# Between causal attention and block D: last shifts turned inside the value products of group 6, one D tile projected before those of group 7, VectorE copies D's first input

**Trace summary.** One profiled execution on the slowest core, in us unless ns is written; L12 is line 12 of the kernel. 1 busy time (PEld: TensorE's weight loads), 2 busy tenths in 40 slices (PEclk: granted clock), 3 DMA queues, 4 the chain that ended last, 5 costly groups with the idle time before them and its releaser, 6 DMA issues.

```text
span 715.1 us, 13153 instructions
## 1 busy us (share of the span) xinstructions
PE 583.7 (82%) x4796; PEld 338.3 (47%) x4796; DVE 506.4 (71%) x946; ACT 471.2 (66%) x1150; POOL 262.0 (37%) x345
## 2 busy tenths in 40 slices
PE   7569997577698998898787878877789889677985
PEld 3322224145345665566553434333567553356763
DVE  6786243965789888987788677179974659985563
ACT  5448997766286887786255556467677649668752
POOL 6013004401188997786355324000354200045400
PEclk9879998889955555557699988799799999989998
DMA  8600000000000000000000000000000000000001
GB/s 304 196 1 1 1 1 2 0 0 1 0 1 2 1 1 1 1 2 2 0 2 1 2 1 1 1 1 0 1 2 4 1 0 0 1 3 2 2 1 30
DMA packets 9347, 10.27 MB, mean 14 GB/s; under 512 B 2906, under 2 KB 8004, under 8 KB 9156
## 3 DMA queue, kind: packets, MB, share of 16 engines
q1 hardware_dynamic: 9284, 9.43, 4.0%
HBM read 8.91 MB, written 0.52 MB: 13 GB/s over the span
## 4 chain that ended last, share of the span: by engine, by line
PE 44%; DVE 37%; ACT 10%; issue 6%; POOL 1%; DMA 1%; DVEq 0%; ACTq 0%; POOLq 0%
PE ps L1819 6%; PE ps L1652 4%; PE ps L1806 3%; PE ps L2002 3%; ACT arena L697 3%; DVE s_nmB L1276 3%; PE ps L1723 3%; DVE s_dss L1442 2%; PE ps L1695 2%; PE ps L1949 2%; DVE s_nmD L1552 2%; PE ps L2281 2%; PE ps L2271 2%; DVE arena L1470 2%; DVE staged L1468 2%
## 5 line engine op out<-in xcount | busy, mean ns | idle before, releaser
L491 POOL TENSOR_SCALAR arena<-arena,s_rB,s_zpu 128x512 uint8<-128x512 f32 x128 | 113.6, 926 | 33.3 <-DVE s_rB L1210 33.1
L735 ACT ACTIVATE arena<-ps,s_nmB 128x512 f32<-128x512 f32 x128 | 86.6, 683 | 31.2 <-DVE s_nmB L1276 30.7
L1276 DVE TENSOR_REDUCE s_nmB<-ps 128x2 f32<-128x1024 f32 x64 | 77.4, 1218 | 9.2 <-PE ps L1806 9.0
L1658 PE MATMUL ps<-ones 128*128 128x512 f16 x164 | 49.3, 455 | 20.8 <-ACT s_rn L688 3.6
L697 ACT ACTIVATE arena<-ps 128x1024 f32<-128x1024 f32 x64 | 60.9, 1026 | 6.5 <-PE ps L1707 6.5
L1819 PE MATMUL ps<-cst,arena 128*128 128x128 f32 x256 | 60.8, 417 | 0.3 <-ACT arena L727 0.3
L1346 DVE TENSOR_REDUCE s_nmx<-ps 128x2 f32<-128x1024 f32 (+1 forms) x64 | 49.6, 819 | 11.8 <-PE ps L1928 11.3
L1819 PEld LDWEIGHTS ps<-cst,arena 128*128 128x128 f32 x256 | 48.9, 218 | 14.1 <-issue 7.2
L1806 PE MATMUL ps<-staged 8*128 8x512 f16 x128 | 44.4, 591 | 9.7 <-ACT arena L735 8.9
L562 POOL COPY arena<-arena 64x512 f32<-64x512 f32 x16 | 11.6, 723 | 95.9 <-PE ps L2147 93.7
L1552 DVE TENSOR_REDUCE s_nmD<-ps 128x4 f32<-128x512 f32 x32 | 22.1, 690 | 30.8 <-PE ps L2185 28.2
(11 more groups left out here) (375 smaller groups left out, 1530.9 us busy)
## 6 DMA issues: line engine op xcount, KB each, us to landing
w_d<-in_wqkv SPq DMA_DIRECT2D x2, 768.0 KB
vec<-in_vec SPq DMA_DIRECT2D x1, 1200.0 KB, 10.3
vec<-in_vec SPq DMA_DIRECT2D x1, 960.0 KB, 8.3
w_h<-in_w SPq DMA_DIRECT2D x2, 341.0 KB
x_tok<-in_x SPq DMA_DIRECT2D x1, 512.0 KB, 4.0
arena<-in_w_f SPq DMA_DIRECT2D x2, 256.0 KB, 7.8
rope<-in_rope SPq DMA_DIRECT2D x1, 512.0 KB, 9.0
w_do<-in_wo SPq DMA_DIRECT2D x2, 256.0 KB
```

What stands on the lines that cost most here:

```text
L491: nc.gpsimd.tensor_scalar(u8[:, n % 4, j // 2, :, 2 * (j % 2)], prob[:, n % 2, j * 512:j * 512 + 512], sm("rB", 8)[:, c:c + 1], sm("zpu", ...
L735: nc.scalar.activation(prob[:, n % 2, j * 512:j * 512 + 512], ps[:, j, :], ACT.Exp, bias=sm("nmB", 8)[:, c:c + 1], accum_out=sm("sumB", 8) ...
L1276: free(V.tensor_reduce(sm("nmB", 8)[:, c:c + 2], ps[:, 2 * half:2 * half + 2, :], X, ALU.max, negate=True), "maxB")
L1658: M(ps[:, 5, :], ones16[:, :], ones16[:, 0:1].to_broadcast([P, 512]), start=True, stop=True)
```

**Old kernel.**

| | before |
|---|---|
| time, median of 3 runs | 718.24 us |
| the profiled execution: its time | 716.8 us |
| the profiled execution: its span | 715.1 us |
| PE busy | 583.7 us (82%) |
| DVE busy | 506.4 us (71%) |
| ACT busy | 471.2 us (66%) |
| POOL busy | 262.0 us (37%) |
| mean granted clock of TensorE | 0.831 |
| chain that ended last | PE 44%; DVE 37%; ACT 10%; issue 6% |

**Reference program.**

```python
# C: causal attention over the image key and the words, then projection
scores = jnp.einsum('bhqd,bhkd->bhqk', q, k) / jnp.sqrt(jnp.float32(HDIM))
scores = jnp.where(causal[None, None], scores, jnp.float32(MASK_OUT))
...
attn = jax.nn.softmax(scores, axis=-1)
out = jnp.einsum('bhqk,bhkd->bhqd', attn, v)
...
# D: one layer
h = shift_token(x)
qkv = h @ wqkv
q, k, v = jnp.split(qkv, 3, axis=-1)
...
q = l2norm(q) * qs
k = l2norm(k) * ksc
q, k = rotary_xpos(q, k)
o = local_attention(q, k, v)
```

**Modification.** On TensorE the loop over pairs stops at the last pair, and its tail is written out in another order. `pv_c(6)` comes after all five units of pair 14, with the transposes of the last shifts (`turn_shifted(15)`) behind its first four matmuls. `project_co(0)` and `turn_back_c(6)` move in between the units of pair 15. `qk_d(0, 0)` comes ahead of `pv_c(7)`; `qk_d(0, 1)` comes behind it, then `turn_back_c(7)`, and `qk_d(0, 2)` after that.

On ScalarE the copy of `pv_c(6)`'s result comes behind the second exponential of pair 15. The two copies of D's first input are left to VectorE. The table load and the squares of tile 0, now read from PSUM and not from the copy in SBUF, come ahead of the copy of `pv_c(7)`'s result.

On VectorE `out_c(6)` moves behind `bias_co(0)`, the two copies of D's first input (64 rows each) come in ahead of `image_values(1)`, and `norms` of tile 0 of layer 0 moves ahead of `out_c(7)`.

```diff
--- before.py
+++ after.py
@@ -771,16 +771,19 @@
                     src = ps[:, 4 + u % 2, :]
                     nc.scalar.activation(shifted_probs(m, i), src.rearrange("p (n c) -> p n c", n=2) if i == 4 else src,
                                          ACT.Exp).then_inc(sem["expC"], 1)
-                if m >= 2 and m % 2 == 0:
+                    if i == 1 and m == PAIRS - 1:
+                        out_turned_c(PAIRS // 2 - 2)
+                if m >= 2 and m % 2 == 0 and m < PAIRS - 2:
                     out_turned_c(m // 2 - 1)
                 if m == H // 2:
                     act.wait_ge(sem["imx"], 1)
                     nc.scalar.activation(eimg[:, 0:TB, :], simg[:, 0:TB, :], ACT.Exp).then_inc(sem["eimg"], 1)
-            copy_shifted(0, 0)
             act.wait_ge(sem["imx"], 2)
             nc.scalar.activation(eimg[:, TB:T, :], simg[:, TB:T, :], ACT.Exp).then_inc(sem["eimg"], 1)
+            load_table(ACT.Sqrt)
+            act.wait_ge(sem["d_mm"], 1)
+            nc.scalar.activation(sqD[:, 0, :], ps[:, 0:2, :].rearrange("p a b -> p (a b)"), ACT.Square).then_inc(sem["d_sq"], 1)
             out_turned_c(PAIRS // 2 - 1)
-            load_table(ACT.Sqrt)
             act.wait_ge(sem["pvC"], 2 * H // 4)
 
             for l in range(DEPTH):
@@ -820,8 +823,9 @@
                         .then_inc(sem["d_ev"], 1)
                     if t >= TB:
                         act.wait_ge(sem["d_ss"], T * l + t - 3)
-                    act.wait_ge(sem["d_ev"], T * l + t + 1)
-                    nc.scalar.activation(sqD[:, t % TB, :], qkvD[:, t, 0:2 * INNER], ACT.Square).then_inc(sem["d_sq"], 1)
+                    if T * l + t:
+                        act.wait_ge(sem["d_ev"], T * l + t + 1)
+                        nc.scalar.activation(sqD[:, t % TB, :], qkvD[:, t, 0:2 * INNER], ACT.Square).then_inc(sem["d_sq"], 1)
                     if t in (TB, T - 1):
                         if t == T - 1:
                             values_d(0)
@@ -1414,10 +1418,18 @@
                     image_values(0)
                 if m in (PAIRS - 4, PAIRS - 3):
                     tables(0, 2 * (m == PAIRS - 3))
-            out_c(PAIRS // 2 - 2)
+            def norms_d(l, t):
+                dve.wait_ge(sem["d_sq"], T * l + t + 1)
+                free(V.tensor_reduce(sm("dss", 16 * T)[:, 16 * t:16 * t + 16],
+                                     sqD[:, t % TB, :].rearrange("p (n c) -> p n c", c=DHD), X, ALU.add), "d_ss")
             image_shift(1)
             bias_co(0)
+            out_c(PAIRS // 2 - 2)
+            dve.wait_ge(sem["turned"], turn_number("d0", 0))
+            free(V.tensor_copy(uT[0:64, 0:512], ps[0:64, 2, :]))
+            step(V.tensor_copy(uT[64:P, 1:512], ps[64:P, 2, 0:511]), "turned_copied")
             image_values(1)
+            norms_d(0, 0)
             out_c(PAIRS // 2 - 1)
 
             f, h = wide["u"], wide["x1"]
@@ -1438,9 +1450,7 @@
                     tables(l, 2)
 
                 def norms(t):
-                    dve.wait_ge(sem["d_sq"], T * l + t + 1)
-                    free(V.tensor_reduce(sm("dss", 16 * T)[:, 16 * t:16 * t + 16],
-                                         sqD[:, t % TB, :].rearrange("p (n c) -> p n c", c=DHD), X, ALU.add), "d_ss")
+                    norms_d(l, t)
 
                 def factors(b):
 
@@ -1478,7 +1488,8 @@
                     for _ in pieces:
                         pass
 
-                norms(0)
+                if l:
+                    norms(0)
                 dve.wait_ge(sem["d_ev"], T * l + 2)
                 first = rotate(0, 1, rotated_k(0))
                 next(first)
@@ -1982,7 +1993,7 @@
                     ins = part(u0, j, 3, 3 * P, False)
                     band(ins, j, four_tiles(4 + u0 % 2)[:, 0::3, :]).then_inc(sem["stC"], 1)
 
-            def pv_c(g):
+            def pv_c(g, between=None):
 
                 b = 4 * g // H
                 if g % (H // 4) == 0:
@@ -2001,6 +2012,8 @@
                             pt, a = prob_v(n), a - 1024
                         ins = M(ps[32 * j:32 * j + 32, 6, P * kt:512], vC[:, TB * b + kt, n % H, :],
                                 pt[:, a:a + 512 - P * kt], start=(kt == 0), stop=(kt == TB - 1))
+                    if kt == 0 and between is not None:
+                        turn_shifted(between)
                 ins.then_inc(sem["pvC"], 1)
 
             def turn_back_c(g):
@@ -2048,7 +2061,7 @@
             turn_pair(0)
             score_pair(0)
             turn_pair(1)
-            for m in range(PAIRS + 1):
+            for m in range(PAIRS):
                 before = m - 1
                 if before >= 0:
                     turn_shifted(before)
@@ -2060,12 +2073,7 @@
                     project_c(2)
                 if m >= 4 and m % 2 == 0:
                     turn_back_c(m // 2 - 2)
-                if m < PAIRS:
-                    score_pair(3 * m + 1)
-                else:
-                    pe.wait_ge(sem["maxC"], 3 * PAIRS)
-                    pe.wait_ge(sem["turned_copied"], turn_number("co", 0))
-                    project_co(0)
+                score_pair(3 * m + 1)
                 if m == 0:
                     pe.wait_ge(sem["zB"], B)
                     turn_entry("bo", 1)
@@ -2077,14 +2085,11 @@
                     shifted_pair(before, (0, 1))
                 if m + 2 < PAIRS:
                     turn_pair(m + 2)
-                if m < PAIRS:
-                    score_pair(3 * m + 2)
-                else:
-                    turn_d(0, 0)
+                score_pair(3 * m + 2)
                 if before >= 0:
                     shifted_pair(before, (2,))
                     shifted_pair(before, (3,))
-                if m >= 3 and m % 2:
+                if m >= 3 and m % 2 and m < PAIRS - 1:
                     if m == 3:
                         pe.wait_ge(sem["entry"], 7)
                     if m == PAIRS - 3:
@@ -2105,13 +2110,25 @@
                 if m == 2:
                     pe.wait_ge(sem["entry"], 6)
                     project_c(1)
+            last = PAIRS - 1
+            pv_c(last // 2 - 1, between=last)
+            shifted_pair(last, (0, 1))
+            pe.wait_ge(sem["maxC"], 3 * PAIRS)
+            pe.wait_ge(sem["turned_copied"], turn_number("co", 0))
+            project_co(0)
+            shifted_pair(last, (2,))
+            shifted_pair(last, (3,))
+            turn_back_c(last // 2 - 1)
+            turn_d(0, 0)
+            shifted_pair(last, (4,))
+            shifted_pair(last, "rest")
             pe.wait_ge(sem["w3_in"], 16 * 5 * DEPTH + 16)
             pe.wait_ge(sem["masks_cast"], 2)
+            qk_d(0, 0)
             pv_c(PAIRS // 2 - 1)
-            qk_d(0, 0)
             qk_d(0, 1)
+            turn_back_c(PAIRS // 2 - 1)
             qk_d(0, 2)
-            turn_back_c(PAIRS // 2 - 1)
             pe.wait_ge(sem["ocn"], B)
             turn_co(1)
             qk_d(0, TB - 1)
```

**After the run.** New time over old: 0.9909, so faster.

| | before | after |
|---|---|---|
| time, median | 717.51 us (4 runs, 716.69 to 719.41) | 711.36 us (4 runs, 710.49 to 712.36) |
| ratio to before | | 0.9909, 95% interval 0.989 to 0.9929 |
| span of the profiled execution | 715.1 us | 708.8 us |
| mean granted clock | 0.831 | 0.832 |

A forecast was written before the change was run, and what follows sets the result against it. TensorE was taken to set the pace until C's last group is turned back, then VectorE. Savings of 4.8 + 0.5 + 1.2 = 6.5 us, clock left out, went with a forecast of 711.5 us, between 706.5 and 716.0.

The forecast's parts named there:

- the three terms of its sum: Savings ahead of VectorE's work on D: 4.8 us projections moved, 0.5 us earlier products, 1.2 us sum of squares; 6.5 us.
- the clock: Group 7's value products ran at 0.50; if the denser order keeps the clock up, another 2.2 us go, outside the sum.
- Tiles off the way: Only tile 1 stays between group 7's products and transposes; saves about 3.9 us by the mean, nearer 4.8 at full clock.
- Tile 0 in idle time: Tile 0, now ahead of group 7's products, fits in TensorE's old idle time; products begin about 0.5 us earlier.
- The sum of squares off the chain: Tile 0's sum of squares, 1.22 us, leaves the chain since VectorE waits there; counted as 1.2 us.
- What was saved ahead of VectorE's row of work on D: VectorE is busy 16.99 of 17.60 us from there, so savings ahead of it should reach the end.
- The two copies that VectorE took over: The two copies moved to VectorE fall into its wait ahead of out_c(7); no cost counted.
- The forecast slower case: Half-clock stretch moves onto D's projections: 11 us of it costs about 9 us, time about 720.7 us; slower 0.05.

**Why the prediction was right, and where its terms were wrong.**

The prediction said 711.5 us, faster; the kernel takes 711.36 us. That the two lie so close is in part luck: the three terms of its sum, 6.5 us, came to 4.69 us in the trace, and the clock, which it had kept out of the sum, made up for it with 2.21 us. (Its sum taken off the 718.24 us that it started from gives 711.7, not 711.5.)

**The main cause.** The kernel is faster because VectorE's `out_c(7)`, which opens its long row of work on D, no longer waits so long for TensorE. Measured from ScalarE's copy of pair 14's shifts, an event that lies ahead of all that the change moves, `out_c(7)` starts 6.45 us earlier (20.00 us after the event in place of 26.45). Three parts of about like size make this up:

- The last exponential of C comes 2.15 us earlier (12.55 in place of 14.70).
- The value products of group 7 run at full clock and take 2.29 us in place of 4.50, which is 2.21 us.
- D's tile 2 no longer stands ahead of the transposes of group 7; with that move alone made in the kernel before, `out_c(7)` came 1.74 us earlier.

The 0.35 us left are mostly tiles 0 and 1: with tile 2 alone moved they took 4.14 us behind products at half clock, and 1.95 and 1.91 us in the changed kernel. VectorE adds 0.44 us behind `out_c(7)`, so that the addition of C's bias for sequence 1 starts 6.89 us earlier (26.09 in place of 32.98). The median time fell by 6.15 us.

In the prediction's own terms the same 6.89 us are 4.02 us for tiles between the products of group 7 and `out_c(7)` (6.40 us before, 2.38 us after), 0.23 us for the earlier start of the products, 0.44 us for the sum of squares, and 2.21 us for the clock; together 6.90.

**Tiles off the way: right in kind, mis-sized.** The prediction put this at 4.8 us, as it took tile 1 to cost 0.9 us once the clock is full. (Three tiles' 5.86 us less 0.9 would be 4.96.) At a granted clock of 1.00 tile 1 took 1.91 us there, and tile 3 took 1.72 us. The reason that it gave was true, since the first of the three tiles did begin at half clock (0.83 granted from 462.00 to 465.00), but small: with the clock kept full and nothing moved, the three still took 5.35 us, so the clock was 0.51 us of the 5.86. A tile's two fp32 matmuls show as four records of the trace, and 0.9 us is about what two of the four take. With tile 2 alone put back, `out_c(7)` started 1.75 us later and the kernel took 713.42 us; with tile 2 alone moved in the kernel before, it started 1.74 us earlier and that kernel took 714.87 us. The Trainium skill says in "FP8 and Floating Point Precision", section "TensorE Precision Notes", that true FP32 takes four passes through the array, and gives in "TensorE: Matmul & The Clock Gate", section "Part 1: The HAM clock gate", 2.4 GHz for the clock that is not throttled. From these two pages of the Trainium skill an estimate is 4 x 512 columns / 2.4 GHz = 0.85 us for a matmul and 1.71 us for a tile. The trace agrees: 1.72 us for tile 3.

**Tile 0 in idle time: wrong.** The prediction had tile 0 fit into TensorE's idle time ahead of the products. With tile 0 alone put back behind them, the products began 1.93 us earlier, `out_c(7)` at the same place within 0.1 us, and the kernel took 710.91 us. Tile 0 pushed the products back by what it took: in the changed kernel its input, VectorE's copies, was there at 456.46 us, and the last exponential, for which the products wait, ended at 456.38 us. So its move is worth nothing. It went into room that the earlier last exponential had made, 2.15 us, and the prediction had no term for that. The early turning of the last shifts is 0.93 us of it by the traces: with the shifts alone turned late again, all that follows came 0.93 us later. The times don't show this part, as the median of that kernel was 709.53 us, below that of the changed kernel. The other 1.22 us stays with the rest of the new order. By the distances in the traces, 0.47 us is the copy of group 6's result, which no longer stands ahead of that of the last shifts on ScalarE; 1.00 us is the transposes of group 6 and C's projection of sequence 0, which no longer stand ahead of pair 15's first units on TensorE; and 0.25 us was lost behind these. That was read from the traces; none of it was undone alone.

**The sum of squares off the chain: mis-sized.** The prediction counted all of its 1.22 us. With it alone put back, the way from `out_c(7)` to the addition of C's bias grew by 0.44 us, from 6.09 to 6.53 us; the times of that kernel (a median of 712.36 us, 707.73 to 714.69) are too wide to tell. In the changed kernel that addition has to wait 0.72 us for TensorE, which projects D's tile 3 between turning and projecting C's output. In the kernel before there was no such wait.

**The clock: held to be possible, and it came.** The prediction left out of its sum the 2.2 us that the products of group 7 would save at full clock. Before, TensorE worked 5.00 of 8.00 us between the products of group 6 and those of group 7, and these ran at 0.50. After, it worked 3.89 of 4.90 us up to tile 0, or 3.93 of 4.97 us up to the products with tile 0 put back behind them, and they ran at 1.00, as in each of the five profiles with the new order or one part of it undone. When ten unread matmuls were put into the gaps of the kernel before and no work was moved, TensorE was busy 7.49 of 8.00 us in the one profile of it, the products took 2.34 us in place of 4.50, and the time fell from a median of 717.41 (19 runs) to 715.51 us (10 runs). So the idle time there is what cost the clock. That the new order keeps the clock by its shorter gaps fits this, but no run opened them again, and which of its moves is enough isn't shown. The Trainium skill, "TensorE: Matmul & The Clock Gate", section "Part 1: The HAM clock gate", says that the throttled state is the default and activity releases it, and lists an idle state at 1.2 GHz and a busy one at 2.4. The trace agrees in the levels, 0.50 and 1.00, and the filled gaps agree that activity keeps the clock up (7.49 of 8.00 us busy, 1.00).

**What held.** What was saved ahead of VectorE's row of work on D did reach the end: from the addition of C's bias to the end of the program it is 240.1 us in the profile before and 239.5 us in that after. The two copies that VectorE took over (0.68 and 0.70 us) stand in the chain of the changed kernel, since tile 0 waits for them, but with tile 0 put back the products did not wait for them and `out_c(7)` came no earlier. The forecast slower case, half clock on D's projections, didn't come: that stretch ran at 1.00. It is not far: with tile 2 put back, TensorE idled 2.40 us, was granted 0.51 behind it, and in that execution 1.67 us more were lost than the tile's 1.75.

**What to carry to other kernels.**

Before pricing a call at another clock, find a row of the same call at that clock, and count how many records of the trace one call makes; a tile priced at half its time made one term wrong by 0.8 us here. A piece of work moved ahead of a wait is free only if its own input arrives earlier than what the wait is for, by as much as the work takes, so look up both ends. And where a burst of matmuls runs at half clock, look at the gaps ahead of it: closing them with unread work was worth 1.9 us here by the medians, about a third of what the whole change brought.

**What the runs showed that was not expected.**

Ten unread 128x512 fp16 matmuls in the gaps brought 1.9 us by the medians, and `out_c(7)` came 2.97 us earlier from the common event (ScalarE's copy of pair 14's shifts). A TensorE pause of 2.40 us (465.50 to 467.90, with tile 2 put back) was followed by a granted clock of 0.51. The products of group 6 meet the half clock in every kernel: in all eight profiles the granted clock was 0.50 from 2 to 7 us after the common event. They took 4.42 us before and, in two parts, 1.86 and 1.79 us after, where those of group 5 took 2.29 us; whether filled gaps would help there was not tried. And executions of the same code drift: the common event lay between 441.06 and 443.53 us in eight profiles, more than most single parts of this change are worth, so parts under 2 us were told apart by distances inside a trace and not by the times.
